# A block opened without GpSimd's drain at its end, in a kernel of decay mixing and mixture of experts

### What is the reference?

```python
xn = _layernorm(x, axis=-1)
x = x + _L0_attn_ref(xn, ...) + _L0_ffn_ref(xn, ...)

# _L0_attn_ref
out = jnp.einsum('bes,st->bet', x, Wr + Wc) + bias

# _L0_ffn_ref: E = 8, TOP_K = 2, D = 512, M = 1792
router_probs = jax.nn.softmax(x_flat @ gate_w, axis=-1)
topk_w, topk_idx = jax.lax.top_k(router_probs, TOP_K)
topk_w = topk_w / jnp.sum(topk_w, axis=-1, keepdims=True)
...
h = jax.lax.ragged_dot(x_rep_sort, w1, group_sizes)
h = jax.nn.silu(h) * jax.lax.ragged_dot(x_rep_sort, w3, group_sizes)
out_sort = jax.lax.ragged_dot(h, w2, group_sizes)
...
out = jnp.einsum('tkd,tk->td', out_rep, topk_w)
```

### What does the change do?

The block is opened with `no_gpsimd_drain=True`. At the block's end each engine other than GpSimd still drains, GpSimd does not, and the engines meet in a barrier that is made of semaphores alone. The waits that the program itself holds, that on `y_added` among them, are as before.

```diff
@@ -382,7 +382,7 @@
         def bc(ap, shape):
             return ap.to_broadcast(shape)
 
-        block = ctx.enter_context(nc.Block())
+        block = ctx.enter_context(nc.Block(no_gpsimd_drain=True))
```

### What did one profiled run look like?

How to read it: one execution, slowest core, us unless ns; L and a number is a source line. 1 busy time by engine, 2 the same in 40 slices (tenths; PEclk the granted TensorE clock), 3 DMA queues, 4 the chain that set the end, 5 groups by cost and what they waited for, 6 DMA issues and landing times.

```text
span 1136.9 us, 16754 instructions
## 1 busy us (share of the span) xinstructions
PE 1088.5 (96%) x6032; PEld 929.2 (82%) x6033; DVE 425.9 (37%) x671; ACT 399.8 (35%) x638; POOL 311.2 (27%) x214
## 2 busy tenths in 40 slices
PE   5888999999999999899999999999999999999993
PEld 2466999988888888799898989899998888888882
DVE  7994433334233333242323432333233323333331
ACT  2423333344234333342324332343333433343332
POOL 5555211033113311322103311133101331133103
PEclk9998999999999999999999999999999999999997
DMA  7162623354216411722335403354114523353313
GB/s 259 74 222 78 198 78 112 112 103 157 89 57 168 157 53 60 191 67 103 112 99 108 141 21 111 111 101 157 47 64 157 112 102 111 111 117 132 111 55 42
DMA packets 93074, 126.78 MB, mean 112 GB/s; under 512 B 5792, under 2 KB 65184, under 8 KB 93024
## 3 DMA queue, kind: packets, MB, share of 16 engines
q1 hardware_dynamic: 82992, 100.17, 26.4%
q0 software_dynamic: 10032, 25.96, 10.6%
HBM read 107.76 MB, written 18.35 MB: 111 GB/s over the span
## 4 chain that ended last, share of the span: by engine, by line
PE 91%; DVE 3%; issue 2%; DMA 1%; POOL 1%; ACT 0%; POOLq 0%; SPq 0%; DVEq 0%; ACTq 0%
PE up_ps L1039 57%; PE out_ps L1058 30%; PE up_ps L943 2%; PE out_ps L983 1%; DVE xn L728 1%; PE up_ps L983 1%; DMA xn_rows<-xn 1%; DVE stats L706 1%; DMA xs<-in_L_attn_x_dram 0%; DMA x_rows<-xn_rows,gather_ids 0%; PE out_ps L973 0%; POOL x_rows L504 0%; POOL out_dram L542 0%; POOLq L299 0%; POOL xs L481 0%
## 5 line engine op out<-in xcount | busy, mean ns | idle before, releaser
L1039 PE MATMUL up_ps<-xT_hi,w_hi 128*128 128x272 f32 (+1 forms) x1344 | 433.2, 322 | 3.0 <-issue 3.0
L1039 PE MATMUL up_ps<-xT_lo,w_hi 128*128 128x272 f32 (+1 forms) x1344 | 433.3, 322 | 0.0
L1039 PE MATMUL up_ps<-xT_hi,w_lo 128*128 128x272 f32 (+1 forms) x1344 | 433.3, 322 | 0.0
L493 POOL TENSOR_TENSOR w_lo<-w_raw,w_hi 128x1024 fp32r<-128x1024 f32 x57 | 151.9, 2665 | 680.6 <-ACT w_hi L613 680.6
L920 DVE TENSOR_TENSOR g<-up_ps,silu 128x272 f32<-128x272 f32 (+1 forms) x168 | 88.1, 525 | 512.6 <-PE up_ps L1039 512.6
L1039 PEld LDWEIGHTS up_ps<-xT_hi,w_hi 128*128 128x128 f32 x1344 | 253.2, 188 | 21.7 <-issue 3.3
L1039 PEld LDWEIGHTS up_ps<-xT_lo,w_hi 128*128 128x128 f32 x1344 | 253.1, 188 | 18.4
L1039 PEld LDWEIGHTS up_ps<-xT_hi,w_lo 128*128 128x128 f32 x1344 | 253.2, 188 | 17.4
L654 ACT ACTIVATE gT_hi<-g 128x272 fp32r<-128x272 f32 (+1 forms) x168 | 83.8, 499 | 340.1 <-DVE g L920 340.1
L1058 PE MATMUL out_ps<-w_hi,gT_hi 128*128 128x512 f32 (+1 forms) x504 | 198.0, 393 | 0.0
L1058 PE MATMUL out_ps<-w_hi,gT_lo 128*128 128x512 f32 (+1 forms) x504 | 196.9, 391 | 0.0
(11 more groups left out here) (135 smaller groups left out, 416.6 us busy)
## 6 DMA issues: line engine op xcount, KB each, us to landing
w_raw<-in_L_ffn_w_dram SPq DMA_DIRECT2D x174, 512.0 KB, 5.5
xs<-in_L_attn_x_dram SPq DMA_DIRECT2D x8, 512.0 KB, 8.5
xn_rows<-xn SPq DMA_DIRECT2D x16, 256.0 KB, 2.1
out_dram<-xs POOLq DMA_DIRECT2D x4, 1024.0 KB, 6.2
x_rows<-xn_rows,gather_ids POOLq DMA_INDIRECT x45, 5.7
out_dram<-x_rows,scatter_ids POOLq DMA_INDIRECT x36, 5.5
w_row<-in_L_attn_weight_dram SPq DMA_DIRECT2D x1, 256.0 KB, 5.5
bias_row<-in_L_attn_bias_dram SPq DMA_DIRECT2D x1, 256.0 KB, 5.5
```

What stands on the lines that cost most here:

```text
L493: pool.tensor_tensor(w2_lo[W2_BUF[c]][:, :], raw[RAW_BUF[c]][:, W13:W13 + W2E], w2_hi[W2_BUF[c]][:, :].bitcast(F32), ALU.subtract).then_in ...
L1039: last = pe.matmul(bank[:, 0:n], lhs[:, block], rhs[:, k, first:first + n], start=(i == 0), stop=(i == 3 * DC - 1))
```

### How fast was the old version?

| what | value |
|---|---|
| time, median of 3 runs | 1139.93 us (1139.77 to 1140.85) |
| the profiled execution's own time | 1138.5 us |
| its span | 1136.9 us |
| its mean granted clock of TensorE | 0.987 |
| TensorE busy (matmuls) | 1088.5 us, 96% of the span |
| VectorE, ScalarE, GpSimd busy | 425.9, 399.8, 311.2 us |
| DMA, mean over the span | 112 GB/s |

### What was predicted before the run?

The work proper was taken as bound by TensorE (96% of the span), the end as set by GpSimd's drain. 1139.93 - 6.7 = 1133.2 us, with some tenths for semaphore order 1133.4 us; range 1132.4 to 1136.5 us.

### What happened to the run time?

The kernel now needs 0.54% less time.

The changed kernel takes 1133.52 us (median of 6 runs, 1132.32 to 1134.55) against 1139.85 us of the kernel before in 6 runs (1139.18 to 1140.85). The ratio is 0.9946, with a 95% interval of 0.9935 to 0.9956. In microseconds that is 6.33 less; the interval's ends times 1139.85 us give 5.0 and 7.4 us. The profiled execution took 1133.04 us with a span of 1131.5 us and a granted clock of 0.986.

What follows compares the result with a forecast made beforehand.

Steps and rivals of the forecast that it cites:

- The end is set by GpSimd's tail and not by TensorE: At the kernel's end: TensorE's last matmul starts at about 1117.6 us; GpSimd's four last scatters and drain run until 1136.7 us.
- The drain lies wholly on the path: At the block's end: GpSimd's 6728 ns drain sets the end, while the other engines, drained long since, wait for it.
- No transfer that the trace shows is still under way in the drain: At the block's end: scatter data is there by 1129.3 to 1129.8 us, the drain begins at 1130.0 us; nothing replaces it.
- Nothing earlier moves; the span goes to 1130.2 us: Whole kernel: only instructions at the end of each engine's program change, so the span goes from 1136.9 to about 1130.2 us.
- 1139.93 us less the drain's 6.7 us, and some tenths for another order of the semaphores: Sum for the kernel's time: 1133.2 us without the drain, 1133.4 us with some tenths for the semaphores' order.
- What GpSimd clears up might have to be done behind the last recorded instruction: Rival, after the block's end: the 6.7 us clearing-up moves there, time stays 1139.9 us though span shrinks; within 0.2% 0.11.

### Why was the prediction right, and where it missed?

The prediction was 1133.4 us, and 1133.52 us was measured. The main cause is the one that it named: GpSimd's drain at the block's end took 6728 ns on the path that sets the end, with nothing else left to do, and without it the kernel ends about that much earlier. This is shown, not only argued: with a drain of GpSimd alone put back behind its last wait, and the new barrier kept, the kernel took 1139.92 us, ratio 1.0004 [0.9995, 1.0014] to the kernel before.

Point by point:

- *The end is set by GpSimd's tail and not by TensorE, though TensorE is busy for 96% of the span.* It held. TensorE's last matmul ends 19 us before the last recorded instruction of the kernel before. An average over the span says nothing of the tail; the instructions of the block's last line do, and drains are not in the busy times at all.
- *The drain lies wholly on the path.* It held. From GpSimd's branch to the end it was 7.1 us before and 0.3 us after; the difference of 6.8 us is the drain's 6.7 within the rounding.
- *No transfer that the trace shows is still under way in the drain, so no wait takes its place.* It held for the kernel's own transfers; the one packet there, 0.01 MB in the first 0.5 us, is on an instruction queue. The program's own wait had let go 0.2 us before the drain began. With 5.6 us of other work of GpSimd put between the last wait and the drain, the drain was no shorter, 6.8 us, and the kernel took 1146.03 us. With the drain put ahead of the last wait, it began at least 1.5 us before the last landing and took 6728 ns again; the kernel took 1137.65 us. So it is not a wait for the scatters. Its length goes by the number of transfers: with one more drain in each superblock the last one fell from 6728 to 386 ns, and the kernel took 1134.40 us.
- *Nothing earlier moves; the span goes to 1130.2 us.* This step missed in the execution that was profiled, whose span is 1131.5 us. Its scatters were issued 1.2 us later, and 1.0 to 1.1 us of this stand before the first superblock already. The program's lines there are the same, and the spans of six runs go from 1130.7 to 1133.0 us, so this is what executions differ by. In the six kernels that were traced, the last scatter is issued at 1123.3 to 1125.3 us, earliest in the kernel before, whose profiled execution took 1138.5 us against a median of 1139.85. The forecast of the span took the landmarks of this one quick execution for the kernel's.
- *1139.93 us less the drain's 6.7 us, and some tenths for another order of the semaphores.* The drain's 6.7 us lie within the measured gain of 6.33 us (5.0 to 7.4). The tenths were given without a row, and the trace does not show them: GpSimd's first semaphore of the barrier follows 0.2 us behind its branch, just as its drain did, and from there to the end it is 0.1 us, where it was 0.2 us from the drain's end. That they brought the sum to 0.1 us from the median is luck.
- *What GpSimd clears up might have to be done behind the last recorded instruction (0.11 for no change).* It did not happen. The changed kernel's profiled execution has a time that is 1133.04 - 1131.5 = 1.5 us longer than its span, where it was 1.6 us before. All six timed runs of it have 1.5 to 1.6 us. Nor did it move to the start: GpSimd's first drain there takes 184 ns, where it took 183 ns.

Two things help in reading such a tail. The last four scatters' records last 1.54 to 1.62 us, but landing takes 5.5 to 6.6 us. The Trainium skill (Perfetto Trace Analysis, section "DMA Instruction — SWDGE (GPSIMD)") says that such a record ends when the descriptors have been made and not when the data has been moved; the trace agrees, with some 1.6 us against 6. The Trainium skill (VectorE: DVE Perf Modes, section "The DRAIN you can't avoid") tells of drains of about 12 ns on all five engines, constant across kernels, that belong to the frame around a kernel. Here the first drains of VectorE, ScalarE, SyncE and TensorE take 7 to 10 ns, which is near it, while GpSimd's first takes 183 ns with the memsets in it that it had issued just before. At the block's end in the kernel before the other engines' drains take 7 to 99 ns and GpSimd's 6728 ns. The measurement decides: a drain's duration is read from its row.

### What carries over to other kernels?

Look at what stands behind the last landing in the trace, in the rows of the block's last line: here a GpSimd drain there was all tail, as the program had already waited for its own transfers. Its length goes by the number of transfers that GpSimd issued since its last drain, here 77 to 97 ns for each, so by these numbers a kernel with few of them would gain little. Where the drain at the end must stay, drains put into GpSimd's idle time on the way did nearly the same here: with one in each superblock, and the last one kept, the kernel took 1134.40 us, against 1133.52 us without the last drain.

### What did the runs show of the hardware that was not expected?

- GpSimd's drain takes time for each transfer that GpSimd issued since its last drain, also for those that landed long ago: behind 87 transfers it took 6728 ns, behind 4 it took 386 ns. What it does for each is not shown. It does not go by bytes: a drain behind 16 transfers of some 7 MB took 1440 ns, one behind 10 of at most 2.5 MB 942 ns.
- The drain does not wait for transfers under way before it begins its work: begun at least 1.5 us before the last scatter landed, it was as long as one begun after it.
- GpSimd stepped through the superblocks without tokens for 2.6 us behind its last issue, in the run with the drain ahead of the last wait (each reading of a size took 290 to 976 ns). In the kernel this stepping is hidden behind the landing; it kept a drain put there from beginning at once.
